# Gate and up products as one-pass matmuls of integer weights with tokens in two parts

**Profile.** The page is one execution under the profiler, slowest core; times in us unless marked ns, Lnnn a source line. Parts: engine busy times, 40 slices in busy tenths (PEclk is TensorE's granted clock), DMA queues, the critical chain, the costliest instruction groups (busy, mean ns, idle before and its releaser), DMA issues.

```text
span 324.2 us, 3809 instructions
## 1 busy us (share of the span) xinstructions
PE 245.3 (76%) x1080; PEld 167.2 (52%) x1080; DVE 239.5 (74%) x610; ACT 153.6 (47%) x390; POOL 162.6 (50%) x204
## 2 busy tenths in 40 slices
PE   0296899988876753469675369769999999998981
PEld 0163655554443543354521248557777877775850
DVE  6969778899339797763648886846786778777796
ACT  3037476655453211642525611636655566574761
POOL 4507177745733315412140353557756686763783
PEclk9999699999979987567975575979999999997997
DMA  7499000000000000000000000000000000000000
GB/s 200 98 288 272 2 4 0 0 2 0 1 2 0 0 0 0 0 1 2 1 0 0 0 2 0 0 0 3 0 0 3 1 0 1 0 2 16 8 24 20
DMA packets 16183, 7.75 MB, mean 24 GB/s; under 512 B 3042, under 2 KB 16034, under 8 KB 16162
## 3 DMA queue, kind: packets, MB, share of 16 engines
q1 hardware_dynamic: 14737, 6.40, 7.8%
q10 hardware_dynamic: 1424, 1.10, 1.1%
HBM read 6.97 MB, written 0.52 MB: 23 GB/s over the span
## 4 chain that ended last, share of the span: by engine, by line
PE 44%; DVE 37%; POOL 9%; ACT 5%; issue 5%; DVEq 0%; POOLq 0%; ACTq 0%
PE PS L1107 6%; PE PS L1108 6%; PE PS L1109 5%; PE PS L709 5%; DVE ACO L1594 4%; POOL PT L397 3%; DVE XN L1172 2%; PE PS L833 2%; PE PS L956 2%; DVE mx L1262 2%; POOL ACP L454 2%; PE PS L819 2%; PE PS L1132 2%; PE PS L784 2%; PE PS L1038 2%
## 5 line engine op out<-in xcount | busy, mean ns | idle before, releaser
L454 POOL TENSOR_TENSOR ACP<-ACP,YS 128x384 f32<-128x384 f32 x48 | 48.6, 1012 | 17.3 <-ACT YS L675 14.9
L675 ACT ACTIVATE YS<-PS,RW 128x384 f32<-128x384 f32 (+2 forms) x96 | 39.9, 473 | 29.6 <-PE PS L1109 24.5
L1591 DVE SCALAR_TENSOR_TENSOR ACD<-PS,RW,ACD 128x128 f32<-128x128 f32 (+2 forms) x88 | 41.4, 471 | 9.2 <-PE PS L1109 6.8
L1107 PE MATMUL PS<-WEh,XTh 128*128 128x512 f32 x96 | 42.9, 446 | 1.7 <-ACT YS L675 1.7
L1108 PE MATMUL PS<-WEl,XTh 128*128 128x512 f32 x96 | 39.2, 409 | 0.0
L1109 PE MATMUL PS<-WEh,XTl 128*128 128x512 f32 x96 | 38.7, 404 | 0.0
L397 POOL TENSOR_SCALAR PT<-PT 128x512 f32<-128x512 f32 x40 | 25.2, 631 | 24.1 <-ACT PT L540 22.2
L411 POOL TENSOR_TENSOR WEl<-WE,WEh 128x384 fp32r<-128x384 f32 x16 | 17.2, 1086 | 32.9 <-ACT WEh L565 32.9
L1262 DVE TENSOR_REDUCE mx<-PS 128x4 f32<-128x616 f32 x32 | 24.6, 793 | 6.2 <-PE PS L784 6.1
L540 ACT ACTIVATE PT<-PS 128x512 f32<-128x512 f32 x40 | 22.4, 597 | 10.6 <-PE PS L819 9.9
L1107 PEld LDWEIGHTS PS<-WEh,XTh 128*128 128x128 f32 x96 | 19.1, 199 | 6.2 <-ACT YS L675 2.1
(11 more groups left out here) (285 smaller groups left out, 575.3 us busy)
## 6 DMA issues: line engine op xcount, KB each, us to landing
WE<-in_L_ffn_q_proj SPq DMA_DIRECT2D x4, 256.0 KB, 5.1
WE<-in_L_ffn_k_proj SPq DMA_DIRECT2D x4, 256.0 KB, 5.1
WE<-in_L_ffn_v_proj SPq DMA_DIRECT2D x4, 256.0 KB, 5.0
OE<-in_L_ffn_o_proj SPq DMA_DIRECT2D x4, 256.0 KB, 5.1
X<-in_x SPq DMA_DIRECT2D x2, 256.0 KB, 3.0
WL<-in_L_xattn_W_f ACTq DMA_DIRECT2D x1, 512.0 KB, 5.4
out<-X SPq DMA_DIRECT2D x8, 64.0 KB, 1.5
WL<-in_L_xattn_W_f ACTq DMA_DIRECT2D x1, 256.0 KB, 5.5
```

What stands on the lines that cost most here:

```text
L454: added = pool.tensor_tensor(acc, first, part(e), ALU.add)
L675: last = act.activation(YS[:, slot, base + off:base + off + z - a], bank(2 + n % RING, z - a, off), ACT.Copy, scale=w[:, t, e:e + 1])
L1107: pe.matmul(bank(k), xh, wh, start=True, stop=False)
L1591: ins = v.scalar_tensor_tensor(acc, src, w, acc, ALU.mult, ALU.add)
```

**Timings so far.**

| what | value |
|---|---|
| median of three executions | 325.82 us |
| the profiled execution, timed | 325.98 us |
| its span in the profile | 324.2 us |
| busy: TensorE, VectorE, GpSimd, ScalarE | 245.3, 239.5, 162.6, 153.6 us |
| feed-forward, first gate matmul to last residual | 93.84 to 123.70 us |
| gate and up matmuls (24 records) | 12.2 us busy |
| down matmuls (48 records) | 7.3 us busy |
| VectorE busy from 97 to 119 us, in the windows read | 19.49 of 22 us |

**Reference program.**

```python
def _L0_ffn_ref(x, w_gate, w_up, w_down):          # w_gate, w_up: 384 x 128 int32, -127..127; w_down: 128 x 384
    SCALE = 1.0 / 127.0
    wg, wu, wd = (w.astype(x.dtype) * SCALE for w in (w_gate, w_up, w_down))
    gate = jnp.einsum('bsd,hd->bsh', x, wg)
    up = jnp.einsum('bsd,hd->bsh', x, wu)
    h = jax.nn.silu(gate) * up
    return jnp.einsum('bsh,dh->bsd', h, wd)

x = x + _L0_xattn_ref(_layernorm(x), ctx_768, ...)
x = x + _L0_ffn_ref(_layernorm(x), w_gate, w_up, w_down)
x = x + _L1_xattn_ref(_layernorm(x), ctx_768, ...)   # its context side: a chain of small quantised products
x = x + _L1_ffn_ref(_layernorm(x), ...)
```

**Change tried.** The integer weights are converted to float without the factor 1/127. The gate and up weights are kept in the one-pass type F32R, and the tokens of a batch are split into a high part (ScalarE copies the bank to F32R) and a low part (VectorE subtracts the high part from the bank). Each gate or up product is two accumulating matmuls, high and low. The factor 1/127 goes into the SiLU's scale, into the multiplication behind it, and, for the down weights, into their copy. There is one buffer for each part, so the second batch's high part waits for all gate steps of the first.

```diff
-        WGT = eb("WGT", [R, 3, HC, R])
+        WGU = eb("WGU", [R, 2, HC, R], F32R)
+        WGD = eb("WGD", [R, HC, R])
...
+        FXh = eb("FXh", [R, T], F32R)
+        FXl = eb("FXl", [R, T], F32R)
...
# ScalarE
-            for m in range(3):
-                act.activation(WGT[:, m, :, :].rearrange("p k c -> p (k c)"), bank(m, HC * R), ACT.Copy).then_inc(S("wgT"), 1)
+            for m in range(2):
+                act.activation(WGU[:, m, :, :].rearrange("p k c -> p (k c)"), bank(m, HC * R), ACT.Copy).then_inc(S("wgT"), 1)
+            act.activation(WGD[:, :, :].rearrange("p k c -> p (k c)"), bank(2, HC * R), ACT.Copy, scale=1.0 / 127.0).then_inc(S("wgT"), 1)
...
-            take_tokens(2, 0, 4)
+            def take_high(b):
+                act.wait_ge(S("ln2_T"), b + 1)
+                if b:
+                    act.wait_ge(S("gate"), HC)
+                act.activation(FXh[:, :], bank(4), ACT.Copy).then_inc(S("fx_hi"), 1)
+
+            take_high(0)
...
-                act.activation(SG[:, n % 2, :], bank(2 * (n % 2)), ACT.Silu).then_inc(S("silu"), 1)
+                act.activation(SG[:, n % 2, :], bank(2 * (n % 2)), ACT.Silu, scale=1.0 / 127.0).then_inc(S("silu"), 1)
                 if n == HC - 1:
-                    take_tokens(2, 1, 4)
+                    take_high(1)
...
# TensorE, ffn_step (the wait of step 0 of batch 1 changes in the same way)
                     if t == 1:
-                        pe.wait_ge(S("ln2_XT"), b + 1)
+                        pe.wait_ge(S("fx_lo"), b + 1)
...
                     for m in range(2):
-                        last = pe.matmul(bank(2 * (n % 2) + m), WGT[:, m, k, :], XNT[:, b * T:(b + 1) * T], start=True, stop=True)
+                        pe.matmul(bank(2 * (n % 2) + m), WGU[:, m, k, :], FXh[:, :], start=True, stop=False)
+                        last = pe.matmul(bank(2 * (n % 2) + m), WGU[:, m, k, :], FXl[:, :], start=False, stop=True)
...
# VectorE
-                v.tensor_scalar(WGf[:, :, :, :].rearrange("p a k c -> p (a k c)"), WGi[:, :, :, :].rearrange("p a k c -> p (a k c)"),
-                                1.0 / 127.0, None, ALU.mult).then_inc(S("wg_f"), 1)
+                v.tensor_copy(WGf[:, :, :, :].rearrange("p a k c -> p (a k c)"), WGi[:, :, :, :].rearrange("p a k c -> p (a k c)")).then_inc(S("wg_f"), 1)
+
+            def tokens_low(b):
+                v.wait_ge(S("fx_hi"), b + 1)
+                v.tensor_tensor(FXl[:, :], bank(4), FXh[:, :].bitcast(F32), ALU.subtract).then_inc(S("fx_lo"), 1)
...
-                    v.tensor_tensor(HH[:, k, :], SG[:, n % 2, :], bank(2 * (n % 2) + 1), ALU.mult).then_inc(S("hid"), 1)
+                    v.scalar_tensor_tensor(HH[:, k, :], bank(2 * (n % 2) + 1), 1.0 / 127.0, SG[:, n % 2, :], ALU.mult, ALU.mult).then_inc(S("hid"), 1)
...
             normalise(3)
+            tokens_low(0)
             add_residual(1)
...
             context_step(4)
+            tokens_low(1)
             context_step(5)
             ffn_step(0, 4)
```

More of the change, by code:

```diff
@@ L930, in ffn_step @@
                     if b:
-                        pe.wait_ge(S("ln2_XT"), b)
+                        pe.wait_ge(S("fx_lo"), b)
                     else:
@@ L955, in ffn_step @@
                         for k in range(HC):
-                            last = pe.matmul(bank(5, C, i * R), HH[:, k, i * R:(i + 1) * R], WGT[:, 2, k, :], start=k == 0, stop=k == HC - 1)
+                            last = pe.matmul(bank(5, C, i * R), HH[:, k, i * R:(i + 1) * R], WGD[:, k, :], start=k == 0, stop=k == HC - 1)
                     last.then_inc(S("ffn"), 1)
```

**Outcome.** Change in run time: +1.2%.

The changed kernel takes 329.36 us (median of 9 runs, 327.52 to 331.06), the kernel before 325.69 us (10 runs beside them): a ratio of 1.0124, with a 95% interval of 1.0098 to 1.0149. It is slower by about 3.7 to 4 us.

The account below looks back on a forecast made before the run. The prediction took VectorE to bound the stretch from the first gate product to the last down product. Loss 1.7 less gain 0.4 gave 1.3 us, plus 0.3 us for a lowered clock: 327.4 us, range 325.7 to 329.3.

Parts of the forecast that it names:

- the direction: Whole kernel: the changed kernel was forecast slower, with chance 0.72, against same 0.16 and faster 0.12.
- the late wait: First feed-forward, ahead of the image product's reading: VectorE, waiting 0.41 us now, was to wait about 1.7 us more.
- VectorE bounds the stretch: First gate product to last down product: VectorE almost gapless; first step shrinks about 1 us, about 0.4 us is left.
- The late subtraction: Second batch, behind the quantisation: 0.7 us subtraction, 1.1 us gate products, 0.3 us image product; about 1.7 us more.
- 0.3 us for the chance that TensorE's clock is lowered: First down product's 24 records: TensorE, idle for longer ahead of them, may have its clock lowered; 0.3 us added.
- The forecast's way to a gain: Last down product: full clock, 2.84 us in place of 4.49, takes off 1.7 us; kernel 325.4 us; faster 0.12.
- VectorE wins nothing back behind it: Behind the first down product's 24 records, which move with the 1.7 us: VectorE is full and recovers nothing.

**Why the prediction was wrong in its size.**

The prediction had the direction and the late wait right, and was 2 us short: 327.4 us forecast, with 329.3 as the upper end, and 329.36 measured.

- **VectorE bounds the stretch, so shorter gate products win only in the first step, about 0.4 us.** That hardly more could be won was right, but the 0.30 us seen ahead of the second context product were luck. The output projection ahead of the gate products, which the change does not touch, took 1.47 us in place of 1.97 (granted clock 0.69 from 93.5 to 95.5 us, and 0.56 before, from 92 to 94 us, the same time behind the token copy), so VectorE's next residual came 0.50 us earlier. With the subtractions left out and the projection at 1.95 us, the context chain's next reading behind the normalisations (`VIS`) came 0.18 us later than before (9.99 us from the token copy, 9.81 before). The first multiplication came 1.36 us earlier, 0.73 of it by shorter products and the rest by an earlier start. But the normalisations behind it waited for GpSimd's rstd (the factor that they multiply by) and then ran beside GpSimd's weight subtractions, 2.50 us in place of 1.71, which the prediction did not count. The Trainium skill, "SBUF — State Buffer", section "SBUF: two separate sides", says that VectorE, in its two-port modes or with two inputs from SBUF, and GpSimd take a shared pair of ports as an exclusive lock. The longer rows are consistent with that, but no row shows the mode and no run here isolates it.
- **The late subtraction puts step (1,1), the second batch's first gate step, and the image product on VectorE's path, about 1.7 us.** Right in mechanism. At the full clock, in the traced execution with idle matmuls, it cost 1.76 us from the quantisation to the reading of the image product. In the changed kernel it was 2.76 us, since the products ran at half the clock.
- **0.3 us for the chance that TensorE's clock is lowered.** This step failed: it was a chance in the forecast and is the main cause of the measured loss. In the trace of the changed kernel TensorE stands idle for most of 99 to 108 us, where it was busy for half of 99 to 102 us and nearly all of 104 to 107 us before, and its granted clock is 0.50 from 108 to 110 us, the lower of the two levels (1.2 of 2.4 GHz). By these rows that cost about 1.0 us ahead of the image product's reading (2.76 less 1.76), 0.57 us in the first down product (3.41 for 2.84) and 0.97 us in the last (5.46 for 4.49): an estimate of 2.5 us from one execution. The last 0.97 us are the least sure: with idle matmuls, and the time back, the last down product still took 5.04 and 5.14 us. The forecast's way to a gain, a full clock in the last down product, did not come.
- **VectorE wins nothing back behind it.** Nearly right: 0.48 us came back between the two residuals (0.97 lost in the last down product, 0.49 in all), as one piece of the ternary weights took 0.36 us where it took 0.85.

Stated outright: the main cause of the loss is that TensorE, given less to do and made to wait, falls to half its clock, and the products that VectorE waits for take longer than what the one-pass products save. With the subtraction and its wait left out, and the tokens' low part with them, the kernel still took 329.02 us; with 16 idle matmuls added to that kernel and nothing else, 325.62 us, the time of the kernel before (ratio 0.9997, 0.9956 to 1.0038). The late wait is the second cause. With the subtraction moved early and the same idle matmuls the kernel took 326.65 us (ratio 1.0018, 0.9981 to 1.0054); with the subtraction moved early alone 329.27 us, and with 22 idle matmuls in the changed order 329.23 us. Only without the late wait and with idle matmuls did the time come back in the median, though for the idle matmuls alone the interval is too wide to say that they do nothing (0.9989 to 1.0121). The mean granted clock, the median of each kernel's executions, goes with this, though it counts the whole span and not this stretch alone: 0.879 in the kernel before, 0.870 in the changed kernel, 0.871 with idle matmuls in the changed order, 0.859 and 0.860 without the late wait, and 0.880 in the two kernels that are back at the time of before.

The Trainium skill, "TensorE: Matmul & The Clock Gate", section "What's actually happening", puts it so: "the default state is throttled, and activity releases the throttle." The traces agree: in the kernel without subtractions the granted clock from 104 to 107 us is 1.00 with the idle matmuls and 0.50 without them.

What stays open: the early subtraction's traced execution took 2.16 us off the changed kernel's stretch from the token copy to the second residual, while the median of its runs did not move. That execution, the fastest of four, has a mean clock of 0.874; the other three have 0.859 and 0.860, below the 0.870 of the changed kernel. That suggests that the clock took back what the order gave, but no trace shows where. In the traced executions with the wait gone and idle matmuls in, that stretch is still 0.70 and 0.93 us longer than before; these two executions, at 326.58 and 326.97 us, took longer than the traced one of before, at 325.98 us, by about as much. That the time is back is shown by the medians, not by these two traces. The kernel before has executions at a low clock too: 7 of 36 have 0.861 or less and took 330.5 to 332.0 us. No trace of such an execution shows where its clock fell.

**What to carry to other kernels.**

A cheaper operation on an engine that nobody waits for saves nothing, and on TensorE it can cost: look at the granted clock of the stretch, and at what TensorE does in the microseconds ahead of the products that others wait for. Where a new wait is put between engines that run their programs in order, ask what stands behind the waiting instruction in that program: here it was the next product of another chain. Price a fall of the clock as a term of the sum, with the rows at either level, when the change makes TensorE idle for longer.

**What was not expected of the hardware.**

TensorE did not show the lower clock as soon as it stood idle: in the changed kernel 99 to 102 us, with 0.38 us of work, still shows 1.00, 104 to 108 us shows 0.56, and the products that came at 108.01 us met 0.50. With idle one-pass matmuls, 0.24 us each (12 in 2.89 us), into a bank that is written anew afterwards, the clock was 1.00 from 104 to 110 us in the traced executions of all three kernels that had them, and the last down product, ahead of which none stood, ran partly at half the clock in each of them (4.38, 5.04 and 5.14 us).
